# Four GNN layers on one core: edge ordering with one scan, table loads in SP's queue, pairs among the basis products, and transposes moved across layer seams

**Profile.** One profiled execution on the slowest core, in us unless ns is written; L12 is line 12 of the kernel. 1 busy time (PEld: TensorE's weight loads), 2 busy tenths in 40 slices (PEclk: granted clock), 3 DMA queues, 4 the chain that ended last, 5 costly groups with the idle time before them and its releaser, 6 DMA issues.

```text
span 1638.7 us, 14347 instructions
## 1 busy us (share of the span) xinstructions
PE 1482.7 (90%) x5653; PEld 872.5 (53%) x5653; DVE 782.7 (48%) x1102; ACT 382.3 (23%) x609; POOL 312.7 (19%) x308
## 2 busy tenths in 40 slices
PE   4888999876997999999999999999999999997676
PEld 1334555443884456864444444446646646644676
DVE  6564899684673112333211334312212213588997
ACT  1122333222212112211000100110010111326786
POOL 2578888830000001110100011000000001100000
PEclk9999999888998999999999999999999999989999
DMA  9898443333330003245300042621001002210011
GB/s 229 264 319 252 109 112 91 95 93 121 103 120 34 0 0 109 76 108 108 97 0 0 0 120 82 141 56 59 0 0 59 1 1 80 73 63 32 32 50 46
DMA packets 57114, 136.73 MB, mean 83 GB/s; under 512 B 17886, under 2 KB 29488, under 8 KB 56403
## 3 DMA queue, kind: packets, MB, share of 16 engines
q1 hardware_dynamic: 23964, 75.92, 15.3%
q0 software_dynamic: 18800, 47.76, 11.3%
q10 hardware_dynamic: 14270, 11.94, 2.8%
HBM read 109.33 MB, written 22.93 MB: 81 GB/s over the span
## 4 chain that ended last, share of the span: by engine, by line
PE 66%; POOL 14%; issue 8%; DVE 7%; DMA 4%; ACT 0%; SPq 0%; DVEq 0%; POOLq 0%; ACTq 0%
PE ps L780 31%; POOL edge_table L633 13%; PE ps L844 12%; PE ps L837 10%; PE ps L850 8%; DVE arena L1727 3%; DMA arena<-in_L_gnn_basis 2%; PE ps L774 2%; DMA edge_table<-arena 1%; DVE arena L1345 1%; PE ps L976 1%; PE ps L934 1%; DVE arena L1711 0%; PE ps L751 0%; PE ps L1027 0%
## 5 line engine op out<-in xcount | busy, mean ns | idle before, releaser
L780 PE MATMUL ps<-arena 128*125 128x512 f32 x1360 | 620.2, 608 | 6.3 <-ACT arena L1107 6.3
L780 PEld LDWEIGHTS ps<-arena 128*125 128x125 f32 x1360 | 252.9, 192 | 294.9 <-issue 287.5
L633 POOL DMA_INDIRECT edge_table<-arena x160 | 230.7, 1442 | 93.0 <-issue 93.0
L844 PE MATMUL ps<-z_rel,wide 125*125 125x512 f32 x800 | 188.5, 398 | 15.8 <-issue 15.8
L844 PEld LDWEIGHTS ps<-z_rel,wide 125*125 125x125 f32 x800 | 150.1, 188 | 55.0 <-issue 17.8
L837 PE MATMUL ps<-arena 125*125 125x512 f32 x400 | 172.0, 593 | 0.0
L850 PE MATMUL ps<-z_sage,counts 125*125 125x512 f32 x600 | 143.9, 400 | 5.3 <-issue 5.3
L1345 DVE SCALAR_TENSOR_TENSOR arena<-arena,att 128x1024 f32<-128x1024 f32 x116 | 142.7, 1278 | 7.0 <-DMA arena<-in_L_gnn_basis 6.7
L751 PE MATMUL ps<-arena 128*128 128x512 f32 x240 | 114.1, 622 | 32.8 <-DMA arena<-in_L_gnn_basis 32.2
L1027 PE MATMUL ps<-arena 125*125 125x129 f32 x800 | 101.2, 285 | 39.4 <-DVE arena L1727 38.9
L1107 ACT ACTIVATE arena<-ps 128x500 f32<-128x500 f32 x80 | 46.2, 585 | 371.2 <-PE ps L774 371.2
(11 more groups left out here) (190 smaller groups left out, 1332.0 us busy)
## 6 DMA issues: line engine op xcount, KB each, us to landing
arena<-in_L_gnn_basis SPq DMA_DIRECT2D x120, 512.0 KB, 5.2
x_resid<-arena POOLq DMA_DIRECT2D x30, 250.0 KB, 2.7
adj_weight<-arena ACTq DMA_DIRECT2D x50, 122.1 KB
counts<-adj_count POOLq DMA_DIRECT2D x1, 6103.5 KB, 34.4
arena<-adj_weight SPq DMA_DIRECT2D x2, 2929.7 KB
arena<-x_resid POOLq DMA_DIRECT2D x20, 250.0 KB, 3.2
arena<-in_L_gnn_W POOLq DMA_DIRECT2D x4, 1024.0 KB, 7.2
arena<-gat_rows SPq DMA_DIRECT2D x6, 625.0 KB, 5.3
```

What stands on the lines that cost most here:

```text
L633: pool.indirect_dma_start(table_d, bass.IndirectOffsetOnAxis(slot[:, c:c + 1], 0), rec[:, c, :], None, bounds_check=last_slot, oob_is_err= ...
L780: last = pe.matmul(bank, lhsT=hT_tile(g)[:, k, :], rhs=w(k), start=(k == 0), stop=(k == KT - 1))
L844: last = pe.matmul(bank, lhsT=wide[0:P, g % 2, k, r, :], rhs=z_rel[0:P, k, r, s, :], start=(k == 0 and r == 0 and s == 0), stop=(k == NT - ...
```

**Timings so far.**

- median of 3 runs: 1639.6 us
- profiled execution: 1640.54 us
- its span: 1638.7 us
- mean granted clock of TensorE: 0.968
- PE busy: 1482.7 us (90%)
- DVE busy: 782.7 us (48%)
- ACT busy: 382.3 us (23%)
- POOL busy: 312.7 us (19%)

**Task.**

```python
w = jnp.einsum('rb,bio->rio', att, basis)        # 30 bases of 512x512, 2 relations
x_j = x[col]
for r in range(2):
    gate = sigmoid(x_j @ gate_w[r, :, 0])
    msgs.append(gate[:, None] * x_j @ w[r])
msg = jnp.where((edge_type == 0)[:, None], msgs[0], msgs[1])
agg = segment_sum(msg, row, num_segments=1250)
return agg + x @ root + bias                     # L0, twice
relu(diag[:, None] * (x @ W0) + segment_sum(vals * (x @ W1)[src], dst) + b)   # L1, twice
h @ Ws_self[l] + (segment_sum(h[src], dst) * inv_deg) @ Ws_neigh[l] + bs[l]   # L2, three times
```

**Change tried.**

- **Edge ordering.** The quotients come from one multiply and a rounding. `same_dst`, `tile_hot`, `running` are 16-bit; the second scan goes: the carried part is added with ten operations of 250 elements under a mask of the first run. `firsts` are spread before product 0, tails carried and fields turned behind product 2, faults and places behind product 6. ScalarE starts the load of x behind `edge_in`.
- **Tables.** `load_table` moves from POOL to SP: tables 0 to 2 behind basis loads 32, 42 and 52, the others among the basis2 loads.
- **Pairs.** Pairs 0 to 13 stand behind products 32, 34, ... 58, the other 36 four a tile in the first nine tiles. A heat is made two pairs ahead.
- **Seams.** TensorE's wait for the next layer's weights goes behind the first aggregation. Eight transposes of the second layer move into that aggregation, and two self products ahead of `w2_ready`. In the aggregations of layers 1 to 5 the first two tiles of the next layer are transposed behind tiles 6 and 8. DVE's late sums come ahead of the epilogue of their tile.

```diff
-PAIR_AT = 42
+PAIR_AT = 32
+PAIRS_FIRST = 14
+PAIR_TILES = 9
+HEATS_AHEAD = 2
+TABLES_AT = [32, 42, 52]
...
+            def load_table(t):
+                sp.wait_ge(scattered[t], 16 * (columns_before(t + 1) - columns_before(t)))
+                if t >= 2:
+                    sp.wait_ge(table_used, t - 1)
+                sp.dma_start(table[:, t % 2], ...).then_inc(table_in[t % 2], 16)
...
+                if n in TABLES_AT:
+                    load_table(TABLES_AT.index(n))
+            for t in range(NT):
+                for i in range(SUMS_PER_TILE):
+                    if SUMS_FIRST + SUMS_PER_TILE * t + i >= (NBAS - SUMS_AT) // SUMS_EVERY:
+                        load_basis2(SUMS_FIRST + SUMS_PER_TILE * t + i)
+                    if i == 0 and t < NT - len(TABLES_AT):
+                        load_table(len(TABLES_AT) + t)
...
-                    if t and c == columns_before(t) + 2:
-                        load_table(t - 1)
-            load_table(NT - 1)
...
+            spread_firsts()
             for n in range(NBAS):
...
-                if n == 1:
-                    spread_firsts()
+                if n == 2:
+                    carry_ranks()
                     turn_fields()
-                if n == 3:
-                    carry_ranks()
-                if n == 9:
+                if n == 6:
                     sum_faults()
-                if n == 11:
                     turn_places()
-                if n >= PAIR_AT and (n - PAIR_AT) % 4 == 0:
-                    pair((n - PAIR_AT) // 4)
+                if n >= PAIR_AT and (n - PAIR_AT) % 2 == 0 and (n - PAIR_AT) // 2 < PAIRS_FIRST:
+                    pair((n - PAIR_AT) // 2)
...
-            rest_products(RGCN0)
-            pe.wait_ge(weights_in, 16 * loads_before(CONV0))
-            for t in range(NT):
-                aggregate_tile(RGCN0, t)
-            transpose_tile(RGCN1, 0)
+            pe.wait_ge(split_done, splits_before(RGCN1))
+            for t in range(NT):
+                aggregate_tile(RGCN0, t)
+                if t >= 2:
+                    transpose_tile(RGCN1, t - 2)
+            pe.wait_ge(weights_in, 16 * loads_before(CONV0))
+            for n in range(2):
+                pe.wait_ge(hT_ready, NT + n + 1)
+                self_product(RGCN1, n)
+                transpose_tile(RGCN1, NT - 2 + n)
             pe.wait_ge(w2_ready, 1)
...
+            def transpose_ahead(l, t):
+                if t in (6, 8):
+                    transpose_tile(l, (t - 6) // 2)
...
         def _(act):
+            act.wait_ge(edge_in, 64)
...
+                if l != SAGE2:
                     for t in range(NT):
+                        if l == CONV1:
+                            std(NT + t)
+                        if t >= NT - 2:
+                            copy_hT(l + 1, t - NT + 2)
...
-            step(dve.tensor_scalar(quo, sd, float(P), None, ALU.is_ge))
-            for k in range(2, NT):
-                step(dve.scalar_tensor_tensor(quo, sd, float(k * P), quo, ALU.is_ge, ALU.add))
+            step(dve.tensor_scalar(quo, sd, 1.0 / P, 0.5 / P - 0.5, ALU.mult, ALU.add))
+            step(dve.tensor_scalar(quo, quo, ROUND, ROUND, ALU.add, ALU.subtract))
...
+            for k in range(NT):
+                last = dve.tensor_scalar(tile_hot[:, k, :], qs_bf, float(k), None, ALU.is_equal)
...
+            step(dve.tensor_tensor(own, running, tile_hot, ALU.mult))
+            step(dve.tensor_tensor(own[:, 0:5, :], own[:, 0:5, :], own[:, 5:10, :], ALU.add))
+            step(dve.tensor_tensor(own[:, 0:2, :], own[:, 0:2, :], own[:, 2:4, :], ALU.add))
...
+            for k in range(1, NT):
+                step(dve.scalar_tensor_tensor(carried, tile_hot[:, k, :], carry[:, k:k + 1], carried, ALU.mult, ALU.add))
...
-            step(dve.tensor_tensor_scan(running_row, same_row, hot_row, 0.0, ALU.mult, ALU.add))
...
+            def next_heat(m):
+                if m < PAIRS:
+                    heat(m)
+                    if (m + 2) % 5 == 0 and m + 2 < PAIRS:
+                        split_edges((m + 2) // 5)
...
             for t in range(NT):
-                epilogue(RGCN0, t)
                 for n in range(SUMS_PAIRED + late * t // NT, SUMS_PAIRED + late * (t + 1) // NT):
                     sum_basis2(n)
+                epilogue(RGCN0, t)
```

More of the change, by code:

```diff
@@ L167, in build @@
         rank = arena[0:RP, 4000:4000 + RC]
-        tile_hot = arena[0:RP, 4250:4250 + NT * RC].rearrange("p (k c) -> p k c", k=NT)
-        same_dst = arena[0:RP, 6750:6750 + NT * RC].rearrange("p (k c) -> p k c", k=NT)
-        running = arena[0:RP, 9250:9250 + NT * RC].rearrange("p (k c) -> p k c", k=NT)
+        qs_bf = arena[0:RP, 4250:4250 + RC // 2].bitcast(BF16)
+        qd_bf = arena[0:RP, 4375:4375 + RC // 2].bitcast(BF16)
+        same_dst = arena[0:RP, 4500:4500 + RC // 2].bitcast(BF16)
+        first_run = arena[0:RP, 4750:4750 + RC]
+        carried = arena[0:RP, 5000:5000 + RC]
+        carry = arena[0:RP, 5250:5250 + NT]
+        tile_hot = arena[0:RP, 5500:5500 + NT * RC // 2].bitcast(BF16).rearrange("p (k c) -> p k c", k=NT)
+        same_rows = arena[0:RP, 6750:6750 + NT * RC // 2].bitcast(BF16).rearrange("p (k c) -> p k c", k=NT)
+        running = arena[0:RP, 8000:8000 + NT * RC // 2].bitcast(BF16).rearrange("p (k c) -> p k c", k=NT)
+        own = arena[0:RP, 9250:9250 + NT * RC // 2].bitcast(BF16).rearrange("p (k c) -> p k c", k=NT)
         first_diag = arena[0:RP, 11750:11750 + RP]
@@ L1096, in _ @@
                 last.then_inc(diag_ready, 1)
-            empty_pair(3)
+            for m in range(BASES - PAIR_AT // 2 - 4, PAIRS_FIRST - 1):
+                empty_pair(m)
             act.wait_ge(basis_used, NBAS)
@@ L1164, in _ @@
                 widen(t)
[L1165 removed]
+                if t >= 4:
+                    copy_hT(RGCN1, t - 4)
+            for t in range(NT - 4, NT):
+                copy_hT(RGCN1, t)
             for t in range(NT):
[L1167 to L1168 removed]
                 open_gates(RGCN1, t)
@@ L1290, in _ @@
-            hot_row, same_row, running_row = (v.rearrange("p k c -> p (k c)") for v in (tile_hot, same_dst, running))
-            step(dve.tensor_tensor_scan(running_row, same_row, hot_row, 0.0, ALU.mult, ALU.add))
-            dve.tensor_copy(tails, running[:, :, RC - 1])
-            dve.tensor_copy(starts, tile_hot[:, :, 0])
-            dve.wait_ge(firsts_spread, 1)
-            dve.scalar_tensor_tensor(later_tile, ps[0:RP, 6, 0:RP], qd[:, RC - 1:RC], tri[0:RP, 0:RP], ALU.is_lt, ALU.mult)
@@ new lines, in _ @@
+            dve.tensor_tensor(rank, own[:, 0, :], own[:, 4, :], ALU.add)
+            dve.tensor_scalar(first_run, qd, qd[:, 0:1], None, ALU.is_equal)
+            dve.wait_ge(carry_ready, 1)
+            step(dve.tensor_copy(carry, ps[0:RP, 6, 128:128 + NT]))
+            step(dve.tensor_scalar(carried, tile_hot[:, 0, :], carry[:, 0:1], None, ALU.mult))
+            for k in range(1, NT):
+                step(dve.scalar_tensor_tensor(carried, tile_hot[:, k, :], carry[:, k:k + 1], carried, ALU.mult, ALU.add))
@@ L1448, in _ @@
                 dve.tensor_copy(wts[64:128, 1, 2 * q:2 * q + 2], ps[64:128, 4 - 4 * q:6 - 4 * q, :]).then_inc(combined_dve, 1)
-            heat(6)
+            for m in range(PAIRS_FIRST, PAIRS_FIRST + HEATS_AHEAD):
+                next_heat(m)
             for t in range(NT):
```

172 lines of the change are left out of this document (82 added, 90 removed).

**Forecast.** POOL's scatters were taken to bound the loop's second half, DVE its first, TensorE what follows. Gains 22.0 + 10.0 + 6.3 = 38.3 us; 1640.5 - 38.3 = 1602.2, less 0.9: 1601 us, range 1584 to 1627 (own range 1590 to 1612).

**Outcome.** The changed kernel takes 1591.55 us (median of 4 runs, 1590.57 to 1592.47), the kernel before 1639.57 (4 runs): a ratio of 0.97, interval 0.9678 to 0.9722. The profiled execution has a span of 1590.7 us, 48.0 less than before. The gain comes in three places. The first aggregation starts 29.2 us earlier (400.02 to 370.81, front). From there to the second layer's aggregation it takes 211.9 us instead of 225.1, 13.3 less. The five later product stages, with the seams ahead of them, give 9.4, and the stand before the last SAGE aggregation, 3.9 longer, takes part of that back.

The account below looks back on a forecast made before the run.

Parts of the forecast that it names:

- the signs that the prediction gave for being wrong: Prediction wrong if the loop's end doesn't follow the scatters, or if the first scatter is not 20 us earlier.
- sum 27: DVE's basis2 sum in tile 6, whose load waits on SP behind the last table; forecast to start at 323.5 us.
- First scatter: Edge ordering: POOL's first scatter starts 21 us earlier, at 35.5 us, between 31 and 48.
- I cost these stands at nothing: TensorE's stands at products 2 and 6 during edge ordering cost nothing; without cover, up to 8 us of basis time.
- The scatters: POOL's 160 indirect DMAs: without table loads 279.1 us instead of 286.6, 1.74 each.
- POOL is held back: Rival: scatter descriptors wait behind DVE's two-input operations, 382 us instead of 279, total 1704 us; chance 0.04.
- What stands behind: Tables in SP's in-order queue hold basis2 loads, so DVE's sums wait for scatters; products end at 377.0, aggregation at 378.
- Costs nothing while the loop starts before 196: Basis stage, longer by nine pairs: loop starts at 174; DVE's own work is 22 us ahead of the tables' bound.
- The 13 us stand: TensorE's 13.07 us wait for weights before the first aggregation goes behind it, worth 12 us.
- Term 1: First aggregation at 378.0 instead of 400.0: gain 22.0 us, 12 from the weights and 10 from the front.
- Term 2: Seam of layers 0 and 1: stand of 9.3 becomes 1.0, plus 1.7 of slow restart; gain 10.0 us.
- Term 3: Other seams: TensorE's five waits on ScalarE's copies end; gain 6.3 us.

Follow-up runs that it names:

- e7: The changed kernel with the load of x issued on ScalarE behind the gathered fields instead of behind the edge arrays: 1593.15 us, ratio 0.9711 to the kernel before.
- e3: The changed kernel with two dummy scans of 2500 elements ahead of the bucket: 1597.7 us, ratio 0.9736 to the kernel before.
- e4: The changed kernel with 30 sums of the first layer's loop making only relation 0, so DVE has less work: 1584.17 us, ratio 0.9653 to the kernel before.
- e5: The changed kernel with tables 0 to 2 behind basis loads 28, 38 and 46: 1591.4 us, ratio 0.9692 to the kernel before.
- e6: The changed kernel with each table's split one pair later: 1590.53 us, ratio 0.9688 to the kernel before.
- e8: The changed kernel with tables at 28, 38, 46, splits one heat later, loop tables behind the third basis2 load, x later: 1575.72 us, ratio 0.9595.
- e1: The kernel before with only the wait for the next layer's weights moved behind the first aggregation: 1641.15 us against 1641.69, ratio 1.0003.
- e10: The kernel before with the overflow value read ahead of the loop and two conditionals made one, weights wait left in place: 1636.95 us, ratio 0.9971.
- e11: The kernel before with both the early overflow read (one conditional) and the weights wait behind the first aggregation: 1627.94 us, ratio 0.9928.
- e2: The changed kernel with early transposes, first two self products and the late sums' place put back as before: 1611.89 us, ratio 0.982 to the kernel before.
- e9: The changed kernel with the load of x issued at once, without the wait for the edge arrays: 1596.81 us, ratio 0.9733 to the kernel before.

**Why the prediction held, and where its steps failed.**

The time, 1591.6, lies in the range and in the forecast's own range, 9.4 us under the 1601. The steps are less good than the sum. Two of the signs that the prediction gave for being wrong came at least in part: the first scatter is 14.5 us earlier and not 20, and the loop's end does not follow the scatters alone (e7: last table 3.8 earlier, aggregation 0.7). The order of the chain, scatters, last table, sum 27, aggregation, is the one forecast; that it alone bounds the loop is not so, and that the time fell into the range is in part luck.

- **First scatter, 35.5 forecast, 42.0 measured.** Landing (6.2, measured 6.07), quotients, `same_dst`, `tile_hot`, halving sums and scan held within some tenths (ten multiply-adds 4.56, forecast 4.5). The step that failed is "I cost these stands at nothing": DVE waited 7.9 us for TensorE. e3 shows that the second wait was the bound of the start, e7 that moving x takes 4.2 of the 6.5 away: x's issue, which held ScalarE, explains the first wait, and the second stays, on products that wait for basis loads. By the estimate from the Trainium skill (VectorE: DVE Perf Modes, Mode 4x_2P) the row copy would be about 0.5 shorter than the 1.4 that my sum had; it took 0.81, so the trace agrees. The scan takes 2.14 ns an element in 16 bits as in 32, twice the 1.1 ns of a product in 32 bits; the Trainium skill (DVE: opcode table, instruction layouts, handler registers and perf-mode slots, section 6) says that the built-in scan runs at half throughput because of its feedback, and the rows agree.
- **The scatters, 279.1 forecast, 270.1 measured.** I took the stretch as fixed, as heats don't grow in number. Their number is not what the stretch followed in these three kernels, but DVE's busy time beside them: 208.8 before, 194.2 after, 172.6 in e4, and the scatters' own time on POOL 230.7, 221.5, 214.8. The rival "POOL is held back" had the right mechanism in the wrong direction.
- **Landing to the last table's issue, 4.4 forecast, 1.3 measured.** I added the median of the earlier trace rows to the scatter's end; it counts from its begin, and this scatter was quicker.
- **What stands behind.** Sum 27 began at 320.0 (323.5), tile 8's low part at 348.8 (352.8), TensorE ended its products at 370.9, 22.1 later (24.2). This chain was named and priced right. "Costs nothing while the loop starts before 196" did not hold: by the fit above the slack was some 2 us, not 22. DVE's need from the loop's start to the aggregation was priced right, 157 + 24 + 1, measured about 182. The slack went on both sides: the loop started at 185 against 174, and the tables' bound fell from 378 to 369. The later start is not the stands, 17.9 us against the 18 that I had. TensorE alone, by my sum, would have had product 32 done at 79 (34 + 26 x 1.73), and it was at 93.6, when the DMAs were 0.96 busy (57 to 84). My 174 let a part of the stands hide under the DMAs' time, but the DMAs bound the first half and the stands came behind it.
- **Waits of DVE.** Forecast on basis2 loads, 6 to 10 us in tiles 4 to 6, and not on tables; found: 52.5 us on tables in the basis stage, and 7.6 on basis2 loads, of it 3.7 at sum 27. The long ones came largely from where the tables and splits stood: 25.1 are left with the tables earlier (e5), 38.3 with the splits later (e6), 13.7 with both and x moved (e8).
- **The 13 us stand.** Forecast: 12 from the weights' wait, and 0 to 1 for the value's earlier read and the ifs. The 12 came, but from both edits together (e1, e10, e11). The 4.17 us of "issue" behind the weights' landing stood in the chain of the kernel before, and I read past it.
- **Term 1, 22.0 forecast, 29.2 measured**: too little for the scatters (9.1 less stretch), for the landing behind them (3.1) and for the tail (3.7), too much for the start (6.5).
- **Term 2, 10.0 forecast, 13.3 measured**: 8.6 are the stand (9.28 to 0.72) against the 8.3 I had; the rest is the slow restart, 1.7 in the forecast, and 3 us that no run divides.
- **Term 3, 6.3 forecast, 9.4 measured, less 3.9**: the waits ended as forecast, and the stages gained more than them, two of the five 3.8 and 3.9 each. The new stand at the last SAGE aggregation was not foreseen. Net 5.5. e2 bears out terms 2 and 3 together: 17.1 behind the aggregation's start, against 13.3 + 9.4 - 3.9 = 18.8.

Against the forecast, in order: first scatter +6.5, scatters -9.1, landing -3.1, table to sum 27 +2.1 (6.6 against 4.5), sum 27 to the aggregation -3.7, layers 0 and 1 -3.3, later seams +0.8: -9.7 in span. The total is good to 0.6% since errors of both signs met.

What stays open: why the aggregation of the changed kernel is 2 us behind both bounds; why the loop starts later in e7; and whether the second block of code is what makes the 5.6 us stand that comes with the early transposes.

**What to carry to other kernels.**

Before a stand is put down to the wait that ended last, list every chain that ended within its length: to cut the shorter of two gives nothing, to cut the longer gives only the difference, and to cut both gives the whole (here 0.7, 4.4 and 12.1 of 13.1). When the bound of a loop is moved, work out the next bound again with every part that moves; here it was 2 us away where the forecast had 22, and three edits that gave nothing alone (e5, e6, e7) were part of an 11 and a 17 us gain once the in-order queue no longer held loads behind a wait that they don't need.

**What the hardware showed that I had not expected.**

- The issue of x's second part on ScalarE's queue took 0.44 us as the first thing on the queues (e9), 1.87 at 24.94 in e7, and 6.60 behind the edge arrays in the changed kernel, with the DMAs full (share 1.02, 330 GB/s in 6 to 14). In e7 they were as full (1.00 in 24 to 27), so that alone doesn't set the time. The engine that issues is held, and its next operation too (it began at 13.37).
- TensorE's read of one value with the branches behind it took 7.26 us (e1), all of it shown as "issue"; in the kernel before, 4.17 of it stood out behind the weights' landing. Two blocks of program code of 16 KB moved in it.
- Ahead of an aggregation with a branch before it TensorE stands 1.3 to 2.1 us, and one block of code lands about where the stand begins; with a second block within the stand it was 5.0 to 6.3.
- A scatter's descriptors on POOL took 1.18 to 2.16 us in the changed kernel, longer where DVE works beside them: 26 us over 160 of them.
